# Load order of x, idle TensorE products and scatter placement in an attention and expert kernel

### What does this kernel compute?

```python
mod = (_silu(c) @ wmod).reshape(2, 6, 1, -1)
sa, ca, ga, sb, cb, gb = (mod[:, i] for i in range(6))
...                                                # ga, gb are kept at least 0.25 from zero
h = _layernorm(x) * (1 + ca) + sa                  # x: (2, 2048, 128) f32
x = x + ga * attn(h)
h = _layernorm(x) * (1 + cb) + sb
x = x + gb * ffn(h)

def attn(x):                                       # gated delta rule, one head of 128
    v = x @ W_write.T; gate = sigmoid(x @ W_gate.T); beta = sigmoid(x @ W_beta.T)
    decay = -exp(A_log) * softplus(x @ W_alpha.T + dt_bias)
    rk = x / norm(x); wk = shifted by one token(rk)
    # by chunks: solve (I + M) A = I, then a scan over chunks with state S
    v_new = v_i - wkcd_i @ S;  o_i = rk_i * exp(dec_i) @ S + attn_i @ v_new
    ...
    return x + (o * gate) @ W_out.T

def ffn(x):                                        # 8 experts, top 1
    aff = x @ centroids.T; e = argmax(aff); alpha = sigmoid(aff[e])
    y = x + relu(layernorm_e(x) @ w1[e].T + b1[e]) @ w2[e].T + b2[e]
    return alpha * y + (1 - alpha) * x
```

### What does the change do?

SyncE waits for the first piece of x before it issues the other three. Of the idle products, all of the first stage go, and behind the schedule 5 of 14 are left. The second chunk of a pair was scattered one iteration after the first for the chunks below 10; now also for chunk 11.

```diff
@@ SyncE
                     sp.dma_start(xs[:, i * nn:(i + 1) * nn, b, :], xv[b, :, i * nn:(i + 1) * nn, :]).then_inc(s_x[i], 16)
                 if i == 0:
                     sp.dma_start(mod_in, wmod).then_inc(s_wmod, 16)
+                    sp.wait_ge(s_x[0], 32)
@@ GpSimd
                 for c in range(NCH):
                     s = STEP_OF[c]
-                    if n == ROW_AT[s] + (c > STEPS[s][0] and c < 10):
+                    if n == ROW_AT[s] + (c > STEPS[s][0]):
                         scatter(c)
@@ TensorE, first stage
-            pe.wait_ge(s_const, N_CONST)
-            for i in range(2):
-                pe.wait_ge(s_var1, i + 1)
-                idle_products(6, 2)
             for g in range(0, NG, 2):
-                pe.wait_ge(s_h, g + 1)
-                idle_products(5, IDLE_FRONT)
-                pe.wait_ge(s_h, g + 2)
-                idle_products(3, IDLE_FRONT)
                 rk_transposes(g)
                 rk_transposes(g + 1)
@@ TensorE, behind the chunk loop
             pe.wait_ge(s_rows, 1)
             idle_products(4, IDLE_TAIL)
             pe.wait_ge(s_sched, 1)
-            idle_products(14, IDLE_TAIL)
+            idle_products(5, IDLE_TAIL)
             pe.wait_ge(s_w2in, 16)
```

### What does the profiler show before the change?

How to read it: one execution, slowest core, us unless ns; L and a number is a source line. 1 busy time by engine, 2 the same in 40 slices (tenths; PEclk the granted TensorE clock), 3 DMA queues, 4 the chain that set the end, 5 groups by cost and what they waited for, 6 DMA issues and landing times.

```text
span 323.0 us, 8054 instructions
## 1 busy us (share of the span) xinstructions
PE 252.0 (78%) x2155; PEld 215.1 (67%) x2156; DVE 239.6 (74%) x973; ACT 211.8 (66%) x737; POOL 162.0 (50%) x236
## 2 busy tenths in 40 slices
PE   0929596798665777999999988435899999999960
PEld 0407464675554466899989887321499999989950
DVE  3799934478999944479999999966078787777860
ACT  2169973498899831468888687462477777677720
POOL 6018894788484100123576776786034444444450
PEclk9995768599999967999999999855999999999995
DMA  7720000000000430000111822232414333333200
GB/s 199 200 80 1 0 3 0 0 4 0 0 0 4 170 94 0 2 0 3 36 48 58 294 65 70 72 122 105 116 30 111 84 96 90 100 86 91 82 31 0
DMA packets 20212, 20.57 MB, mean 64 GB/s; under 512 B 7616, under 2 KB 18116, under 8 KB 19920
## 3 DMA queue, kind: packets, MB, share of 16 engines
q1 hardware_dynamic: 17392, 13.78, 15.3%
q0 software_dynamic: 2784, 6.37, 5.6%
HBM read 12.56 MB, written 8.01 MB: 64 GB/s over the span
## 4 chain that ended last, share of the span: by engine, by line
PE 49%; ACT 20%; DVE 18%; issue 6%; DMA 2%; POOL 2%; SPq 1%; ACTq 0%; DVEq 0%; POOLq 0%
PE bank L1684 11%; PE bank L1694 11%; PE bank L1401 4%; PE bank L1465 2%; PE bank L1423 2%; ACT kd_all L737 2%; ACT wkbe_all L735 2%; ACT vb_all L744 2%; DMA x_all<-x 2%; PE bank L1561 2%; PE bank L1568 2%; ACT rk_all L676 2%; ACT rk_all L662 1%; DVE ring L1121 1%; PE bank L1551 1%
## 5 line engine op out<-in xcount | busy, mean ns | idle before, releaser
L622 POOL DMA_INDIRECT out<-h_all,vb_all x39 | 38.1, 977 | 52.4 <-DVE h_all L1340 50.9
L1684 PE MATMUL bank<-vb_all,rk_all 128*128 128x128 f32 x312 | 43.7, 283 | 1.4 <-ACT vb_all L857 1.4
L1694 PE MATMUL bank<-m_all,h_all 128*128 x312 | 42.1, 278 | 2.1 <-issue 1.0
L1319 DVE TENSOR_SCALAR h_all<-bank,b_sb 128x128 f32<-128x128 f32 x78 | 23.8, 347 | 24.2 <-PE bank L1684 19.2
L1694 PEld LDWEIGHTS bank<-m_all,h_all 128*128 128x128 f32 x312 | 37.9, 192 | 4.0 <-issue 3.9
L1684 PEld LDWEIGHTS bank<-vb_all,rk_all 128*128 128x128 f32 x312 | 37.8, 191 | 2.1 <-ACT vb_all L857 2.0
L605 POOL DMA_INDIRECT bucket<-work,slot_i x32 | 32.0, 999 | 8.0 <-issue 7.7
L596 POOL TENSOR_TENSOR ring<-ring,mods 128x256 f32<-128x256 f32 x16 | 11.6, 725 | 44.6 <-DVE ring L1121 44.6
L857 ACT ACTIVATE vb_all<-bank,ln_b_sb,ln_g_sb 128x128 f32<-128x128 f32 x39 | 17.9, 459 | 21.0 <-PE bank L1676 19.7
L1401 PE MATMUL bank<-ones_bf,ident_bf 128*128 128x512 bf16 x81 | 25.9, 471 | 4.1 <-DVE sched_i L1300 2.8
L853 ACT ACTIVATE rk_all<-rkT_all 128x512 f32 x39 | 24.5, 633 | 6.5 <-issue 6.1
(11 more groups left out here) (259 smaller groups left out, 816.8 us busy)
## 6 DMA issues: line engine op xcount, KB each, us to landing
vb_all<-bucket SPq DMA_DIRECT2D x39, 130.0 KB, 2.1
x_all<-x SPq DMA_DIRECT2D x8, 256.0 KB, 5.3
rkT_all<-w_t SPq DMA_DIRECT2D x1, 2048.0 KB, 7.6
m_all<-w_t SPq DMA_DIRECT2D x1, 2048.0 KB, 8.7
bucket<-blank SPq DMA_DIRECT2D x1, 1040.0 KB, 5.1
out<-h_all,vb_all POOLq DMA_INDIRECT x39, 2.2
bucket<-work,slot_i POOLq DMA_INDIRECT x32, 2.6
h_all<-b SPq DMA_DIRECT2D x1, 512.0 KB, 4.5
```

The costliest lines, as they stand in the source:

```text
L622: pool.indirect_dma_start(out=out_rows, out_offset=bass.IndirectOffsetOnAxis(ap=tile_rows[u][:, COL_ID:COL_ID + 1].bitcast(U32), axis=0), ...
L1319: ins = dve.tensor_scalar(hidT[u % 2][:, c * P:(c + 1) * P], bank[2 + u % 2][:, c * P:(c + 1) * P], b1_sb[:, c:][:, bass.ds(e // P, 1)], 0 ...
L1684: ins = pe.matmul(bank[2 + 2 * half + u % 2][:, at * P:(at + 1) * P], w1_tile[:, u % 4, c * P:(c + 1) * P], zT[u % 2], start=True, stop=True)
L1694: ins = pe.matmul(bank[6 + u % 2][:, 0:D], hidT[u % 2][:, c * P:(c + 1) * P], w2_rows[:, c * D:][:, bass.ds(e, D)], start=(c == 0), stop=( ...
```

### How fast was the old version?

| What | Value |
|---|---|
| time, median of 3 | 324.1 us |
| profiled execution: its own time, its span | 324.93 us, 323.0 us |
| TensorE, VectorE, ScalarE, GpSimd busy | 78%, 74%, 66%, 50% |
| mean granted TensorE clock | 0.894 |
| VectorE's first read of x; its two waits for x | 4.9 us; 3.6 us in all, longest 2.4 us |
| landing of the eight x transfers, least, median, most | 2.8, 5.3, 6.9 us |
| one transpose of rk (L1417), least, median, most | 272, 374, 476 ns |
| loads of tiles from the bucket (39), median to landing | 2.1 us |

### What was expected?

The prediction saw no single limit, with effects in the first 60 us and the turn into the expert loop. Its terms, -1 + 0 - 0.4 + 1.3 = -0.1 us against 324.1 us, gave 323.8 us, range 320.6 to 327.2.

### Did it help?

The kernel now needs 1.1% more time.

The kernel after the change takes 329.06 us (median of four runs, 327.26 to 329.44) against 324.64 us before, measured beside it: a ratio of 1.011, with a 95% interval of 1.007 to 1.015. By the ratio it is slower by about 3.6 us (the two medians lie 4.4 us apart), and the forecast of 323.8 us (320.6 to 327.2) missed it.

What follows compares the result with a forecast made beforehand.

Steps and rivals of the forecast that it cites:

- the price of the cold start: Turn into the expert loop: trimmed products end some 4 us before the first tile, clock rises in loop: +1.3 us.
- The load order of x: First 60 us: second piece of x, issued after the first is in, lands about 1 us earlier: -1 us.
- The idle products of the front: First 60 us: the 3.43 us removed come back through slower transposes and small products: 0, give or take 1.5 us.
- The scatters: Turn into the expert loop: loads issued when last scatter has landed, only about 0.4 us can be won: -0.4 us.

### Why was the prediction wrong?

**The main cause.** The changed kernel is slower, by 1.1% or 3.6 us, because the idle products behind the schedule were cut from 14 to 5. TensorE then stands idle for 3.09 us before the first expert tile arrives and runs the first three tiles at 1.2 instead of 2.4 GHz; they take 9.67 instead of 6.09 us. With the 14 put back and everything else left as changed, the kernel took 325.41 us instead of 329.06 us, a ratio of 1.001 (0.997 to 1.004) to the kernel before. The cut alone, in the kernel before, cost 0.6% (0.3 to 1.0%), some 2.0 us.

**The step that failed: the price of the cold start.** The prediction said that the trimmed products would end about 4 us before the first tile, that "the clock [...] will rise in the loop instead", and put +1.3 us on it. They ended 3.09 us before it, and although the clock rose once in the products (at 226.1 us), it fell at 229.5 us, ahead of the tile, and rose again only in the loop: the mechanism was right, the term too small. From the first product on a tile to the end, the kernel before takes 93.5 us and the changed one 97.2 us, so the term is +3.7 us. No length was given for the cold stretch, and 1.3 us fits one of a few microseconds; it lasted from 229.5 to 239.8 us. In it tiles followed each other every 3.0 us where a warm kernel needs 2.0 (transposes at 229.91, 232.95 and 235.95 us, against 229.54, 231.53 and 233.51 us). The trace before could have warned of this: the first decay products started at 59.33 us and the clock rose only at 63.7 us, and from 37.8 to 46.6 us of the front TensorE was busy all the time at 0.50. (The terms of the sum make 324.0 us; the forecast said 323.8. The slip of 0.2 us changes nothing.)

The Trainium skill (TensorE: Matmul & The Clock Gate, Part 1) holds that the point at which the clock rises is "run-variable", since the hardware watches activity in a window that runs on its own and doesn't start with the work. The traces agree: unbroken idle products raised the clock 2.7 us after the first of them in the changed kernel, 3.7 us in the kernel before and in the one with the cut from 14 to 5 alone, and 4.4 to 4.5 us in three other kernels that kept the 14. Nine products last 3.5 to 4.0 us, so whether they raise it at all differs from trace to trace: with the cut and the moved scatters, and the front as before, they did not within 4.0 us. The 18 of the kernel before last 5.9 us and more. The same page of the Trainium skill (HAM oscillation) describes waits for data that put a matmul loop back to half clock at each turn. The changed kernel's wait for its first tile did the same, once. Here the clock also fell behind shorter gaps than the rule of that section of the Trainium skill names: with the cut alone, idle stretches of 1.55 and 0.72 us around the first tile's transpose came ahead of the fall at 229.4 us. The waits of about 0.7 us inside the first tiles by themselves did not lower the clock in the four traced kernels that kept the 14 products.

**The load order of x: -1 us forecast, -0.3 to -0.6 us measured.** VectorE starts on the second piece at 9.36 instead of 9.65 us. The transfer itself took 3.61 instead of 6.27 us in the chain, but was issued 2.4 us later (5.64 against 3.28 us). Eight kernels were traced, four with each order. With the old one VectorE starts on it at 9.46 to 10.00 us, with the new one at 8.88 to 9.36 us; the means are 0.56 us apart. The direction was right, the size was over by a factor of two to three.

**The idle products of the front: 0 forecast, 0 measured, but not for the reason given.** Of the removed products 5.2 us (3.43 and 1.75) stood on the chain, and their removal brought nothing: from VectorE's start on the second piece to the first decay product it takes 49.68 us before and 49.67 us after. The prediction had the transposes pay it back, at 214 ns each behind the idle products and up to 476 ns without them. That compares the distance between two in a row with the duration of one; the clock was at 0.50 there in both kernels, and eight transposes take 1.91 us in the timeline before and 1.95 us after. What paid it back were the gate logits: the clock rose at 46.6 us before, and the last 16 took 1.96 us where they now take 3.59 us at 0.50, the 16 ahead of them 1.92 against 3.58 us; and the latter wait 1.25 us for ScalarE's copies. In two of the four traces that kept these idle products the clock rose at 45.1 and 43.9 us, and the same stretch took 48.7 us; in the four traces without them it took 49.7 us each time. So they can be worth up to 1 us. The two front edits alone took 325.78 against 324.92 us, a ratio of 1.001 (0.997 to 1.005).

**The scatters: -0.4 us forecast, the first load 0.55 us later.** The prediction had the loads of tiles wait for the last scatter to land. In the kernel before they waited for the schedule, as SyncE's waits show: the first load came 3.46 us behind it, and no wait for a scatter stood between. The move turned this round. The schedule was to come 2.5 us sooner and came 0.46 us sooner (223.14 against 223.60 us): GpSimd's h2 of the last chunk waited 0.57 us for its input and started 1.66 us sooner, and most of that was lost behind it, where from 206 to 215 us VectorE and TensorE, and no longer GpSimd, are on the chain of waits. The last scatter came 0.93 us later (224.86 against 223.93 us), 0.57 us of it by that wait, and SyncE now waits 1.4 us for it behind the schedule. By itself the moved pair is worth nothing (324.83 against 324.92 us). Beside the cut of the idle products it takes the schedule, and with it their end, 1.0 us further from the loads: the idle gap before the first tile is 2.65 us in that trace, against 1.55 us with the cut alone.

**The ledger**, before against after: -0.3 us at the first decay product and another -0.6 us up to 125 us of the trace; +1.2 us from there to GpSimd's first h2 (137.53 against 137.19 us), where the clock stood at 0.50 for 6.8 us (123.7 to 130.5 us) against 3.4 us before (125.1 to 128.5 us); +0.2 us from there to the first load; -0.2 us from load to first product; +3.7 us from there to the end. The sum is 4.1 us, the difference of the spans. The 1.2 us is not put down to an edit: with the 14 products back and all else as changed, the clock stood at 0.50 there for 3.4 us too, and the loss is not in that trace.

### What carries over to other kernels?

Price a trim of idle products by what the engine meets afterwards, not by the length of the products. Here each of the nine that were cut took 0.2 to 0.45 us of an otherwise idle engine, and the cut cost some 2 to 3.6 us. In these traces only the idle products that ran in one go from the schedule to within 0.24 us of the first tile handed the TensorE-bound loop a clock at full speed. The first load of a tile took from 2.1 to 3.2 us to land, so products cut to fit the shorter time would have left a gap of a microsecond in the longer; that the gap alone then costs the clock was not tested. In the front, which is bound by three engines in turn, removing 5.2 us of idle products from the chain gained nothing, and in two of four traces those that stayed were worth 1 us. And look up which event releases a load before moving the work ahead of it: here it was the schedule and not the scatters, and the move made it the scatters.

### What was not expected of the hardware?

The clock's return took longer behind a cold start in real work than behind idle products: 7.6 to 9.8 us from the first tile in the four kernels that had it at 0.50 or lost it there, against 2.7 to 4.5 us of idle products without a break. The first two of these tiles have waits of 0.7 us for ScalarE in them. That these waits delay the return is not shown: in the front of the kernel before TensorE has no wait between 37.8 and 46.6 us, and the clock stood at 0.50 for these 8.9 us, with gate logits, idle products and transposes one behind the other. A trim that leaves the clock at full speed for a moment gains nothing by it: in the changed kernel it was at 1.00 for 3.4 us, 2.7 of them with TensorE idle, and the loop started as cold as where it had never risen.
